# Expert feed-forward by sorted rows instead of dense, in a one-core decoder block

**Profile.** The page is one execution under the profiler, slowest core; times in us unless marked ns, Lnnn a source line. Parts: engine busy times, 40 slices in busy tenths (PEclk is TensorE's granted clock), DMA queues, the critical chain, the costliest instruction groups (busy, mean ns, idle before and its releaser), DMA issues. The chain is left out here.

```text
span 1137.2 us, 16798 instructions
## 1 busy us (share of the span) xinstructions
PE 1031.2 (91%) x5372; PEld 768.4 (68%) x5372; DVE 681.5 (60%) x1235; ACT 510.6 (45%) x1631; POOL 512.8 (45%) x444
## 2 busy tenths in 40 slices
PE   6997799999999989999999895777898988998997
PEld 3656467777777767777777664556676766776785
DVE  1346466766767666776667976466657565657322
ACT  1221155555555555555666453454434343544221
POOL 0111355555445554555567645345535253434232
PEclk8886699999999999999999997899899999999999
DMA  5001121122211221112232000112000000000000
GB/s 195 1 1 38 33 56 51 33 62 63 74 34 33 62 62 52 52 33 61 71 82 68 24 24 25 38 42 72 1 12 17 10 1 28 10 1 1 20 1 18
DMA packets 32208, 44.35 MB, mean 39 GB/s; under 512 B 6825, under 2 KB 19433, under 8 KB 32105
## 3 DMA queue, kind: packets, MB, share of 16 engines
q1 hardware_dynamic: 32123, 43.28, 13.5%
HBM read 24.38 MB, written 2.10 MB: 23 GB/s over the span
## 5 line engine op out<-in xcount | busy, mean ns | idle before, releaser
L516 POOL TENSOR_TENSOR p<-p,pinv 128x512 f32<-128x512 f32 x128 | 133.0, 1039 | 248.8 <-DVE pinv L720 248.6
L990 ACT ACTIVATE p<-ps,nmax 128x128 f32<-128x128 f32 x512 | 180.8, 366 | 107.4 <-DVE nmax L713 105.1
L511 POOL TENSOR_TENSOR qa<-qa,qs 128x512 f32<-128x512 f32 x128 | 163.6, 1278 | 33.3 <-DMA qs<-qt 33.2
L597 POOL TENSOR_TENSOR actl<-act_t,acth 128x512 fp32r<-128x512 f32 (+1 forms) x68 | 88.5, 1302 | 170.8 <-ACT acth L1106 170.7
L1115 PEld LDWEIGHTS ps<-ka,qa 128*128 128x128 f32 x1024 | 138.4, 196 | 3.6
L1115 PE MATMUL ps<-ka,qa 128*128 128x128 f32 x1024 | 137.0, 278 | 0.0
L704 DVE TENSOR_TENSOR qa<-ps,rope 128x512 f32<-128x512 f32 x128 | 87.7, 685 | 77.5 <-PE ps L1115 77.2
L1004 ACT ACTIVATE oTh<-ps 128x256 fp32r<-128x256 f32 x128 | 49.1, 383 | 165.3 <-PE ps L1115 165.3
L1106 ACT ACTIVATE acth<-act_t 128x512 fp32r<-128x512 f32 (+1 forms) x68 | 43.0, 632 | 171.6 <-DVE act_t L922 171.4
L1115 PE MATMUL ps<-hh,wfh 128*128 128x512 f32 (+1 forms) x272 | 113.7, 418 | 0.8 <-DVE x L732 0.8
L1115 PE MATMUL ps<-hh,wfl 128*128 128x512 f32 (+1 forms) x272 | 110.0, 404 | 0.0
(11 more groups left out here) (167 smaller groups left out, 2048.0 us busy)
## 6 DMA issues: line engine op xcount, KB each, us to landing
qs<-qt SPq DMA_DIRECT2D x256, 64.0 KB, 2.0
raw_m<-in_head SPq DMA_DIRECT2D x8, 896.0 KB, 5.6
raw_v<-in_head SPq DMA_DIRECT2D x8, 640.0 KB, 4.4
stage<-in_wgu SPq DMA_DIRECT2D x32, 128.0 KB, 2.4
x<-in_xT SPq DMA_DIRECT2D x4, 512.0 KB, 6.2
v<-in_ctx SPq DMA_DIRECT2D x8, 256.0 KB, 3.5
stage<-in_wd SPq DMA_DIRECT2D x16, 128.0 KB, 2.4
out<-x SPq DMA_DIRECT2D x4, 512.0 KB, 3.3
```

Source lines behind the costliest of these rows:

```text
L511: pool.tensor_tensor(query, query, qs[:, m % 2, :], ALU.subtract).then_inc(q_set, 1)
L516: pool.tensor_tensor(p[:, m % 2, :, :], p[:, m % 2, :, :], pinv[:, m % 2, :].unsqueeze(2).to_broadcast([128, HG, S]), ALU.mult).then_inc(s ...
L597: pool.tensor_tensor(actl[0:w, f % 3, :], act_t[0:w, f % 2, :], f32(acth[0:w, f % 3, :]), ALU.subtract).then_inc(actl_set, 1)
L990: last = act.activation(p[:, m % 2, hd, :], bank(S_BANK + m % 2)[:, hd * S:hd * S + S], ACT.Exp, bias=nmax[:, m % 2, hd:hd + 1], accum_out ...
```

**Starting point.**

| | before |
|---|---|
| median of 3 runs (lowest to highest) | 1142.53 us (1139.11 to 1143.26) |
| profiled execution's own time / its span | 1138.96 us / 1137.2 us |
| PE (TensorE matmul) busy | 1031.2 us, 91%, 5372 matmuls |
| DVE (VectorE) / ACT (ScalarE) / POOL (GpSimd) busy | 681.5 / 510.6 / 512.8 us |
| last addition of attention's output begins | 736.50 us |
| additions of the four chunks' feed-forward: the last two begin | 1055.70 and 1132.34 us |

**Computes.**

```python
B, S, H = (2, 128, 256); E, K = (8, 2); F = 176; FS = 704
...
x = hidden_states.reshape(-1, h)
probs = jax.nn.softmax(x @ Wr, axis=-1)
routing_weights, selected = jax.lax.top_k(probs, K)
C = jnp.einsum('tk,tke->te', routing_weights, jax.nn.one_hot(selected, E, dtype=x.dtype))
expert_out = jax.vmap(lambda wg, wu, wd: _swiglu(x, wg, wu, wd))(Wg, Wu, Wd)
moe_out = jnp.einsum('te,eth->th', C, expert_out)
shared = jax.nn.sigmoid(x @ Wsg) * _swiglu(x, Sg, Su, Sd)
out = moe_out + shared
...
x = x + attn(_layernorm(x))
x = x + wkv(time_decay, time_first, _layernorm(x), ctx_2048)
x = x + ffn(_layernorm(x))
```

**Change tried.** The shared part stays dense: 6 tiles of 128 a chunk, 24 in all, in 34 slots of two halves. The waves of tokens 512 to 2047 start every 8 halves, so that the recurrence of one wave runs beside the routing of the one before; `xw`, `sqw`, `stat` and `rinv` get two buffers, and the second norm and the routing get a PSUM bank of their own. The expert part works on rows. In attention's second and third groups, 65 DMAs fill a DRAM scratch of 129 tiles of 128 rows with a row of zeros whose target is out of the way. Each wave transposes its normalized tokens into rows, counts with matmuls how many earlier tokens chose each expert, and scatters each token twice (by four indirect DMAs of 128 rows a wave) to the next free row of its expert's part of the scratch, with the target row and the weight behind the 256 features. From the counts a table is made that tells for each of 39 row tiles (the most that 4096 rows in 8 experts can fill) which scratch tile and which expert it is. After the shared tiles, SyncE and TensorE read the table into registers; each row tile is loaded, transposed, run through its expert's weights (the moving operand, at an address taken from the register), transposed, projected, weighted and scattered by an indirect DMA to the token's row of a second scratch. When all are out, the two rows of each token are read back, transposed and summed on TensorE, and added to `x`, chunk by chunk, with the output's store. The experts' 16 weight pieces are loaded and split during the shared tiles. The diff, cut to its core:

```diff
--- before.py
+++ after.py
...
+FTS = -(-FS // 128)
+TILES = NCH * FTS
+PIECES = FTS + 2 * E
+EARLY = 4
+NW = TOK // WT
+RW = D + 2
+NT = TOK * TOPK // 128 + E - 1
+HT = TOK * E // 128
+RING = 6
+YR = 3
+FILL = 2
+FILLS = -(-(HT + 1) // FILL)
+NCONST = 113
+NOWHERE = 1e9
...
+TILE_SLOTS = (0, 2, 4, 6, 8, 10) + tuple(range(12, 18)) + tuple(range(20, 26)) + tuple(range(28, 34))
+PE_HALF = {0: (0,), 1: (1,), 2: (2,), 8: (11,), 9: (12,), 10: (13,), 11: (14,), 13: (16, 17), 14: (18,)}
+DVE_HALF = {0: (0,), 1: (1,), 2: (2,), 3: (3, 4), 4: (6,), 5: (7, 8), 6: (9,), 7: (10,), 8: (11,), 9: (12,),
+            10: (13,), 11: (14,), 12: (15,), 14: (18,)}
+ACT_HALF = {0: (0,), 2: (3,), 4: (5,), 8: (11,), 10: (13,), 11: (14,), 13: (16, 17)}
+POOL_HALF = {1: (1,), 3: (3,), 4: (6,), 6: (8, 9), 9: (12,), 11: (14,), 15: (19,)}
+PE_TAILS = {0: ((0, 17), (0, 18)), 1: ((1, 16), (1, 17)), 3: ((1, 18),)}
+DVE_TAILS = {1: ((0, 18),), 4: ((1, 18),)}
+ACT_TAILS = {0: ((0, 17),), 2: ((1, 16),), 4: ((1, 17),)}
+POOL_TAILS = {2: ((0, 19),), 6: ((1, 19),)}
...
+            def fill_scratch(j):
+                lo, hi = FILL * j, min(FILL * j + FILL, HT + 1)
+                sp.dma_start(hs_d.rearrange("(n p) c -> p n c", p=128)[:, lo:hi, :],
+                             hrow[:, 0, 0, :].unsqueeze(1).to_broadcast([128, hi - lo, RW])).then_inc(fill_in, 16)
...
+                    if BQ <= BQ * gi + k < BQ + FILLS:
+                        if BQ * gi + k == BQ:
+                            sp.wait_ge(fill_set, 1)
+                        fill_scratch(BQ * gi + k - BQ)
...
+            sp.wait_ge(table_set, 1)
+            sp.wait_ge(scattered, 16 * WB * TOPK * NW)
+            for i in range(NT):
+                tile = sp.value_load(tabi[0:1, 0, i:i + 1], min_val=0, max_val=HT)
+                now(sp, y_out[i % RING], 16 * (i // RING))
+                sp.dma_start(rows[:, i % RING, :], hs_d.rearrange("(n p) c -> n p c", p=128)[bass.ds(tile, 1), :, :]
+                             .rearrange("a p c -> (a p) c")).then_inc(rows_in[i % RING], 16)
+            for j in range(RING):
+                sp.wait_ge(y_out[j], 16 * len(range(j, NT, RING)))
+            for c in range(NCH + 1):
+                if c < NCH:
+                    now(sp, comb_done, c - 1)
+                    for k in range(TOPK):
+                        sp.dma_start(ysr[:, c % 2, k, :, :], ys_d[TOK * k + CH * c:TOK * k + CH * c + CH, :]
+                                     .rearrange("(b p) n -> p b n", p=128)).then_inc(ys_in[c % 2], 16)
+                if c:
+                    sp.wait_ge(comb_added, KT * c)
+                    sp.dma_start(out_d[:, :, toks(c - 1)], x[:, :, toks(c - 1)]).then_inc(out_done, 16)
             sp.wait_ge(out_done, 16 * NCH)
...
+                elif part == 19:
+                    pool.wait_ge(hrow_set, w + 1)
+                    pool.wait_ge(meta_set, w + 1)
+                    for b in range(WB):
+                        for k in range(TOPK):
+                            pool.indirect_dma_start(
+                                hs_d, bass.IndirectOffsetOnAxis(pos[:, WB * w + b, k:k + 1], 0), hrow[:, b, k, :],
...
+            for i in range(NT):
+                pool.wait_ge(yrow_set, i + 1)
+                pool.indirect_dma_start(
+                    ys_d, bass.IndirectOffsetOnAxis(row_at[:, i % RING:i % RING + 1], 0), yrow[:, i % YR, :],
+                    None, bounds_check=TOPK * TOK + NT * 128 - 1, oob_is_err=True).then_inc(y_out[i % RING], 16)
...
+            def row_places(w):
+                weighed = chosen[:, w % 2, :, :, :]
+                dve.wait_ge(cnt_done, w + 1)
+                wave.link(dve.tensor_tensor(place[:, :, :], bank(C_BANK)[:, 0:WB * E].rearrange("p (b e) -> p b e", e=E),
+                                            cf[:, 87:87 + E].unsqueeze(1).to_broadcast([128, WB, E]), ALU.add))
+                wave.link(dve.tensor_tensor(weighed, weighed,
+                                            place[:, :, :].unsqueeze(2).to_broadcast([128, WB, TOPK, E]), ALU.mult))
+                wave.link(dve.tensor_reduce(placed[:, :, :], weighed, AX.X, ALU.add))
+                if w == 0:
+                    dve.wait_ge(fill_in, 16 * FILLS)
+                now(dve, scattered, 16 * WB * TOPK * w)
+                dve.tensor_copy(pos[:, WB * w:WB * w + WB, :], placed[:, :, :])
+                dve.tensor_copy(hrow[:, :, :, D:D + 1],
+                                cf[:, 2 * WB * w:2 * WB * w + 2 * WB].rearrange("p (b k o) -> p b k o", b=WB, o=1))
+                dve.tensor_copy(hrow[:, :, :, D + 1:], wts[:, WB * w:WB * w + WB, :].unsqueeze(3)).then_inc(meta_set, 1)
...
+            def take_shared(c):
+                dve.wait_ge(down_done, FTS * (c + 1))
+                dve.wait_ge(sg_set, WAVES * (c + 1))
+                for m in range(KT):
+                    wave.link(dve.tensor_tensor(bank(Z_BANK + m), bank(Z_BANK + m), sgs[:, c % 2, :], ALU.mult))
                 for m in range(KT):
                     dve.tensor_tensor(x[:, m, toks(c)], x[:, m, toks(c)], bank(Z_BANK + m), ALU.add
                                       ).then_inc(z_added, 1)
...
+            for i in range(NT + 2):
+                if 0 <= i - 2:
+                    j = i - 2
+                    dve.wait_ge(ah_set, j + 1)
+                    dve.tensor_tensor(al[:, j % 2, :], bank(EAT_BANK)[:, 0:256], f32(ah[:, j % 2, :]), ALU.subtract
+                                      ).then_inc(al_set, 1)
+                if 0 <= i - 1 < NT:
+                    j = i - 1
+                    dve.wait_ge(gated_set, j + 1)
+                    now(dve, aT_done, j - 1)
+                    dve.tensor_tensor(acts[:, j % 2, 0:FE], gated[:, j % 2, :], bank(EGU_BANK)[:, FE:2 * FE], ALU.mult
+                                      ).then_inc(acts_set, 1)
+                if i < NT:
+                    dve.wait_ge(hTh_set, i + 1)
+                    dve.tensor_tensor(row_at[:, i % RING:i % RING + 1], rows[:, i % RING, D:D + 1], spare[:, i:i + 1],
+                                      ALU.min)
+                    dve.tensor_tensor(hTl[:, i % 2, :], bank(ET_BANK)[:, 0:D], f32(hTh[:, i % 2, :]), ALU.subtract
+                                      ).then_inc(hTl_set, 1)
+            for c in range(NCH):
+                for m in range(KT):
+                    dve.wait_ge(comb_done, c + 1)
+                    dve.tensor_tensor(x[:, m, toks(c)], x[:, m, toks(c)], bank(4 + 2 * (c % 2) + m), ALU.add
+                                      ).then_inc(comb_added, 1)
...
+            for i in range(NT + 3):
+                if 0 <= i - 3:
+                    j = i - 3
+                    act.wait_ge(dn_done, j + 1)
+                    if j >= YR:
+                        act.wait_ge(y_out[(j - YR) % RING], 16 * ((j - YR) // RING + 1))
+                    act.activation(yrow[:, j % YR, :], bank(EY_BANK + j % 2)[:, 0:D], ACT.Copy,
+                                   scale=rows[:, j % RING, D + 1:]).then_inc(yrow_set, 1)
+                if 0 <= i - 2 < NT:
+                    j = i - 2
+                    act.wait_ge(aT_done, j + 1)
+                    now(act, dn_done, j - 1)
+                    act.activation(ah[:, j % 2, :], bank(EAT_BANK)[:, 0:256], ACT.Copy).then_inc(ah_set, 1)
+                if 0 <= i - 1 < NT:
+                    j = i - 1
+                    act.wait_ge(gu_done, j + 1)
+                    now(act, acts_set, j - 1)
+                    act.activation(gated[:, j % 2, :], bank(EGU_BANK)[:, 0:FE], ACT.Silu).then_inc(gated_set, 1)
+                if i < NT:
+                    act.wait_ge(rT_done, i + 1)
+                    now(act, gu_done, i - 1)
+                    act.activation(hTh[:, i % 2, :], bank(ET_BANK)[:, 0:D], ACT.Copy).then_inc(hTh_set, 1)
...
+            for h in range(HALF_SLOTS):
+                slot = h // 2
+                mine, others = half_parts(PE_HALF, PE_TAILS, h)
+                t = TILE_SLOTS.index(slot) if slot in TILE_SLOTS else None
+                for part in mine:
+                    pe_part(*part)
+                if t is not None and h % 2 == 0:
+                    c, f = t // FTS, t % FTS
                     if f == 0:
                         pe.wait_ge(hl_set, WAVES * (c + 1))
                     if c == 0:
+                        pe.wait_ge(piece_l, f + 1)
+                    now(pe, silu_done, t)
+                    hidden(bank(G_BANK)[0:fws(f), :], 0, f, c).then_inc(gate_done, 1)
+                for part in others:
+                    pe_part(*part)
+                if t is not None and h % 2 == 0:
+                    now(pe, mix_done, t)
+                    hidden(bank(U_BANK)[0:fws(f), :], KT * 128, f, c).then_inc(up_done, 1)
+                if t is not None and h % 2 and t >= 2:
+                    down(t - 2)
+            down(TILES - 2)
+            down(TILES - 1)
+            pe.wait_ge(piece_l, PIECES)
+            pe.wait_ge(table_set, 1)
```

(112 more changed lines are left out.)

547 lines of the change are left out of this document (308 added, 239 removed).

**Effect.** Change in run time: +3.6%.

The changed kernel takes 1182.24 us in the median of 4 runs (1182.19 to 1187.66); the kernel before took 1142.89 us beside it (1139.11 to 1143.34). The ratio is 1.0364, with a 95% interval of 1.0339 to 1.0390. The profiled execution took 1182.19 us, its span is 1180.4 us and its mean granted clock 0.894 (before: 1138.96, 1137.2 and 0.947).

What follows compares the result with a forecast made beforehand. TensorE was taken to bound the last 396 us; waves 235, row tiles 160, start 8 and combine 38 sum to 441 us in their place, with a few for the fill: 1185 us, range 1115 to 1260.

Steps and rivals of the forecast that it cites:

- TensorE as the bound of this phase: Last 396 us: TensorE bounds, 4.4 us a dense tile; removing 44 of 68 tiles takes away about 195 us.
- The wave at 33 us: Waves beside shared tiles after attention: 33 us a wave, then two half-empty stretches, about 235 us in all.
- The row tile at 3.8 us: 39 row tiles behind the waves: 3.8 us a tile over 42 steps, 160 us, and 8 us to start.
- Combine at 38 us: After the row tiles: scatters land, 4 MB come back, 2 MB go out, with the sums about 38 us.
- Attention up to 10 us longer: Attention ahead stays about as it is; 65 fill DMAs in its queue are allowed up to 10 us.
- The other side, 1085 us: Waves overlap as planned (200 us), row tiles at 2.5 us (105 us), 38 us behind; faster by over 0.5%: chance 0.2.
- Direction and cause: Whole kernel slower, by over 0.5% with chance 0.75; row tiles are added behind the waves with nothing else running there.
- the price of the dense tiles: Last 396 us: the 44 removed dense tiles were worth about 195 us at 4.4 us each.

**Why the total was right, and which of its terms were not.**

**The main cause.** The dense expert tiles were cheap where they stood, because the waves that ran beside three of the four chunks took nearly as long without them. Their replacement stands in a stretch where nothing runs beside it, and costs its whole length. With 14 of the 19 matmuls of every expert tile left out of the kernel before, it took 1079.34 us, 62.6 us less, though 44 tiles fill 194 us of TensorE at the 4.4 us a tile of the chunk without waves. What stayed of the tiles in the chunk without waves costs 23 us, by an estimate from the 49 us that this chunk then took, so the dense experts were worth 63 to 86 us. The row path that does their work in the changed kernel takes 161 us: 123 us for 39 row tiles, one after another, and 38 us to land the rows, read them back, add them and write the output. What row tiles would cost beside the waves, no run shows.

**The account, as a sum.** Dense experts -63, overlap of the waves -42 (with waves that start twice as far apart the changed kernel took 1224.11 us, 42 more), attention -7, last output of the kernel before -4 (it is within the 38), row path +161: +45 us. The spans differ by 43.2 us, the medians by 39.4 us. That it closes is no proof: the first term is a floor, measured in the kernel before, the second was measured in the changed one, and the counting and row places that each wave has more are in no term of their own. The 7 us that the scatters cost lie within these terms.

**TensorE as the bound of this phase: wrong for the stretches beside waves.** The prediction read from the kernel before that TensorE bounds this phase, because it was busy 89 to 94 of 106 us there, and so gave 44 dense tiles 195 us. The busy share was high because tiles filled the time that the waves took anyway. Three runs show it. With 14 of 19 matmuls of each expert tile out, the chunks with two waves took 95 us in place of 106 or 107, and only the chunk without waves fell far, from 77 to 49 us. With the shared tiles' first products done twice, 67 us of TensorE more, the waves followed each other every 40.2 us against 40.3. With 14 of 18 matmuls of each shared tile out they still needed 37.2 us each. A lower clock does not explain these times: in the two runs that take matmuls away it fell beside the waves, to 0.65 to 0.68 and to 0.50, but TensorE's norm and logit steps of a wave took only 3.9 and 2.8 us longer.

**The wave at 33 us: too small.** The prediction gave each of the six waves, which start while the one before is still in its routing, 33 us, and 235 us to their whole stretch. A wave took 40.3 us and the stretch 289 us. This term failed by +54 us. The estimate took a wave's cost from the 15 us by which a chunk with waves is longer than one without, and from VectorE's busy time; neither is the length of a chain of dependent steps over four engines. On that chain the next wave's recurrence starts only after the last one's additions to `x`:

```profile
807.09 0.75 DVE L928 TENSOR_TENSOR x<-x,ps 128x256 f32<-128x256 f32 x2
809.89 1.28 DVE L879 TENSOR_TENSOR xw<-x,ps 128x512 f32<-128x512 f32 x2 [2.06 <-PE ps L1359]
```

The first `xw` is the next wave's centring, the second that of the last wave's second norm. TensorE had the next wave's mean ready by 801.84 us, but one semaphore counts the means of both waves, and VectorE's wait ended only with the mean that follows the additions. The two waves hold different tokens, so it is the order and the shared semaphore that tie them here, and not the data; a kernel that loosens them was not run. One at a time, a recurrence took 24 to 35 us; with the former wave's routing served in the same engines' order it took 35 to 41. Moving the end of the routing one half slot later shortened TensorE's wait for the counts from 36.1 to 24.8 us and changed nothing (1184.04 us), so that wait is not the cause.

**The row tile at 3.8 us: too large.** The prediction gave 39 row tiles 168 us with their start. A tile took 2.98 us, all of them 123 us, an error of -45 us. The prediction strung ScalarE's and VectorE's passes together; the kernel's interleaving hides them behind 2.45 us of TensorE and a gap of some 0.5 us in each turn, where TensorE's read of the tile's expert into a register stands.

**Combine at 38 us: right.** That is what the prediction gave to the landing of the rows, reading them back, the sums and the output, and it measured 38 us. The parts differ a little: a 512 KB transfer took 6.3 us from issue to landing where the prediction had read 3.3 us from the output transfers, but these overlap the sums. The chain at the end:

```profile
1142.20 2.42 DMA ys<-yrow,row_at
1144.74 0.39 SPq L558
1145.17 5.01 DMA ysr<-ys
1150.23 6.73 PE ps L1359 x32
```

The last row scatter lands 2.42 us after it was issued, the first read back 5 us later, and then TensorE's sums begin.

**Attention up to 10 us longer: wrong.** The prediction allowed that for the 65 transfers that fill the scratch. Attention ended 6.9 us earlier. The 64 fill transfers of 258 KB raise the traffic from 55 to 90 GB/s between 120 and 600 us, and TensorE is busy for 468.3 us there against 468.1 before: they cost nothing that shows. The gain lies in the part from 600 us on (130 us against 137), where the first two waves are; what made it, no run shows.

**The other side, 1085 us, failed on one of its two halves.** For a faster kernel the prediction wanted waves that overlap as planned, 200 us, and row tiles at 2.5 us. The waves took 289 us; the row tiles came within half a microsecond of it.

So the total of 1185 us was met partly by luck: +54 us of the waves and -45 us of the row tiles cancelled, with 7 us of attention. Direction and cause (a row path with nothing beside it) were forecast; the price of the dense tiles was not.

**What to carry to other kernels.**

Work beside a chain of dependent steps is worth less than its busy time: before replacing it, read its worth from a run that leaves it out (here 63 to 86 us of 194). A sparse form that needs a stretch of its own must fit into that worth, not into the busy time of the dense one. And where an experiment shall take TensorE's time away, take matmuls away: narrowing them to 32 columns left nearly all of it here, as the granted clock fell to 0.5 at the same time.

**What the runs showed of the hardware.**

**Narrow matmuls.** With 128x128 weights changed each time, matmuls of 32 columns came every 0.21 us at a granted clock near 0.5, those of 512 columns every 0.23 us at full clock. The row tiles' down matmuls of 256 columns came every 0.12 us (six in 0.70 us) at 0.96, so at the higher clock fewer columns do take less time. The weight load's records were longer at the lower clock as well (columns: busy us, mean ns | idle before), here the shared tiles of the kernel that cuts them to 32 columns:

```profile
L1360 PEld LDWEIGHTS ps<-hh,wfl 128*128 128x128 f32 x76 | 25.3, 333 | 0.0
```

and the kernel before, in its fourth chunk:

```profile
L1115 PEld LDWEIGHTS ps<-hh,wfl 128*128 128x128 f32 x64 | 12.0, 188 | 2.8
```

The Trainium skill, "TensorE: Matmul & The Clock Gate", section "LDWEIGHTS (loading the stationary operand)", puts a load at the columns over 1.2 ns, 107 ns for 128, whatever the rows. If that holds for the higher clock, I estimate 213 ns at half of it. The spacing of 0.21 us in the trace agrees, if a narrow matmul is paced by its load; the records of the loads, 188 and 333 ns, are longer than either.

**Granted clock.** While the waves run it was 0.71 to 0.80 in the changed kernel, where it had been 0.95 to 0.97. The engine was busy 44 to 79% of those stretches, and 84 to 88% of the earlier ones. With the first products doubled it was 0.81 over the waves, with 14 of 18 matmuls of each shared tile out 0.50, the lower level of 1.2 GHz. TensorE's norm and logit steps of a wave took 7.4 us at 0.81, 8.6 at the 0.70 of the changed kernel over the same stretch and 11.4 at 0.50. The pitch was 40.2, 40.3 and 37.2 us, so the clock is worth a few microseconds a wave and not the main part of it.

**VectorE's scans beside GpSimd.** The scan of a wave took 1.23 us in all waves of the kernel before, and 1.68 us in the mean of the six after. VectorE's timeline in the changed kernel, the scan of the first wave and that of the last:

```profile
741.04 2.05 DVE L895 TENSOR_TENSOR_SCAN pp<-wdec,kp 128x516 f32<-128x516 f32 x1
...
942.77 1.23 DVE L895 TENSOR_TENSOR_SCAN pp<-wdec,kp 128x516 f32<-128x516 f32 x1
```

GpSimd's timeline at the first of them:

```profile
740.20 1.81 POOL L670 TENSOR_TENSOR wfl<-stage,wfh 128x768 fp32r<-128x768 f32 x1
```

The slow one began beside a GpSimd operation of 768 columns. All three slow scans of that kernel (2.05, 1.92 and 2.43 us) began while GpSimd ran such an operation (the other two of 704 columns), the three fast ones did not; what they took more (0.82, 0.69 and 1.20 us) is about what that operation still had to run (0.97, 0.84 and 1.34 us). With the scatters left out the mean was 1.76 us, so they are not the reason. With the shared tiles, and GpSimd's part of them, cut to 32 columns it was 1.23 again; there that first operation had ended before the scan. The Trainium skill, "GPSIMD Engine Reference", section "1. Specifications", says that GpSimd shares its SBUF interfaces with VectorE and contends with instructions that read two inputs there; the trace agrees, with 0.8 us on this scan, which reads `wdec` and `kp`.
